# Layer normalisation's reciprocal root: exp(-ln/2) on ScalarE in place of a power on GpSimd

**Trace summary.** One profiled execution on the slowest core, in us unless ns is written; L12 is line 12 of the kernel. 1 busy time (PEld: TensorE's weight loads), 2 busy tenths in 40 slices (PEclk: granted clock), 3 DMA queues, 4 the chain that ended last, 5 costly groups with the idle time before them and its releaser, 6 DMA issues.

```text
span 411.2 us, 9802 instructions; the slowest of 8 cores (406.1 to 411.2 us)
## 1 busy us (share of the span) xinstructions
PE 320.1 (78%) x4102; PEld 265.0 (64%) x4102; DVE 243.3 (59%) x648; ACT 150.7 (37%) x348; POOL 48.4 (12%) x53
## 2 busy tenths in 40 slices
PE   0748886579999999897761899899786459997866
PEld 0436775569999998785651677776575346775755
DVE  4694444526545456555342888889356636987535
ACT  1403122004333433334011466656463102555560
POOL 4370100006740400000000000000000100000000
PEclk9985997869999999998896899999999586999998
DMA  7700005671400300000202000000000186000000
GB/s 171 263 1 2 0 21 142 159 181 41 103 4 14 91 3 2 2 2 12 68 1 57 21 3 2 2 2 4 2 0 2 38 153 118 2 4 2 0 2 27
DMA packets 19147, 17.67 MB, mean 43 GB/s; under 512 B 1184, under 2 KB 18080, under 8 KB 18464
## 3 DMA queue, kind: packets, MB, share of 16 engines
q1 hardware_dynamic: 19104, 17.05, 17.5%
HBM read 12.59 MB, written 4.46 MB: 41 GB/s over the span
## 4 chain that ended last, share of the span: by engine, by line
PE 57%; DVE 15%; ACT 10%; DMA 8%; issue 7%; POOL 1%; SPq 1%; POOLq 0%; DVEq 0%; ACTq 0%
PE SB L837 9%; PE MB L939 8%; PE SB L859 7%; PE SB L808 6%; ACT PT L1075 4%; PE SB L820 4%; DVE xn L1277 3%; DMA QH<-q_scratch 3%; DVE MX L1225 3%; ACT sq L1136 2%; PE TB L737 2%; PE TB L849 2%; DMA QO<-slots_q 2%; PE SB L812 2%; PE SB L745 2%
## 5 line engine op out<-in xcount | busy, mean ns | idle before, releaser
L1075 ACT ACTIVATE PT<-SB 128x512 f32<-128x512 f32 x156 | 84.9, 594 | 111.7 <-PE SB L859 111.5
L1225 DVE TENSOR_REDUCE MX<-SB 128x128 bf16<-128x512 f32 (+3 forms) x122 | 100.2, 825 | 23.5 <-PE SB L808 12.5
L1233 DVE TENSOR_REDUCE NM<-TB 128x2 bf16<-128x256 bf16 (+2 forms) x83 | 38.7, 467 | 34.5 <-PE TB L849 34.2
L859 PE MATMUL SB<-negident_b,NM 128*128 128x256 bf16 (+1 forms) x372 | 50.0, 263 | 9.0 <-DVE NM L1233 9.0
L808 PE MATMUL SB<-QO,KO 128*128 128x128 bf16 x368 | 35.2, 230 | 18.6 <-DMA KO<-slots_k 7.7
L837 PE MATMUL SB<-QH,W 128*128 128x128 f32 x320 | 48.9, 291 | 0.0
L720 POOL TENSOR_TENSOR rs<-var,minus_half 128x2 f32<-128x2 f32 x16 | 11.1, 691 | 277.9 <-DVE nhvar L1259 277.9
L808 PEld LDWEIGHTS SB<-QO,KO 128*128 128x128 bf16 x368 | 23.6, 102 | 31.3 <-issue 17.9
L859 PEld LDWEIGHTS SB<-negident_b,NM 128*128 128x128 bf16 x372 | 31.3, 99 | 16.3 <-DVE NM L1233 11.6
L737 PE MATMUL TB<-ident_b 128*128 128x128 bf16 x550 | 37.1, 229 | 5.8 <-POOL rs L720 5.8
L837 PEld LDWEIGHTS SB<-QH,W 128*128 128x128 f32 x320 | 41.5, 195 | 0.0
(11 more groups left out here) (211 smaller groups left out, 405.9 us busy)
## 6 DMA issues: line engine op xcount, KB each, us to landing
QH<-q_scratch SPq DMA_DIRECT2D x4, 1024.0 KB, 8.7
W<-packed_dram SPq DMA_DIRECT2D x1, 1874.0 KB, 16.0
PT<-packed_dram SPq DMA_DIRECT2D x1, 968.5 KB, 8.5
W<-packed_dram SPq DMA_DIRECT2D x1, 932.0 KB, 10.7
slots_k<-K SPq DMA_DIRECT2D x4, 192.0 KB, 4.5
slots_q<-Q SPq DMA_DIRECT2D x4, 192.0 KB, 3.1
KP<-slots_k SPq DMA_DIRECT2D x4, 192.0 KB
QP<-slots_q SPq DMA_DIRECT2D x4, 192.0 KB
```

The lines of the kernel that those rows point to most:

```text
L859: ins = pe.matmul(dst, NM[:, r, i:i + 1].broadcast_to([P, P]), negident_b[:, :].unsqueeze(1).broadcast_to([P, reps, P]), start=False, stop ...
L1075: act.activation(probs(a, 2 * it + hg)[:, t, h0:h0 + nh, i0:i0 + ni], slots(a, r)[:, t, :, :], ACT.Exp, scale=8.0 ** -0.5).then_inc(draine ...
L1225: ins = dve.tensor_reduce(dst, src, AX.X, ALU.max)
L1233: dve.tensor_reduce(NM[:, r, 0:q], TB[:, 0:P * q].rearrange("p (q j) -> p q j", q=q), AX.X, ALU.max).then_inc(rowmax_ready, 1)
```

**Old kernel.**

| what | value |
|---|---|
| time, median of 3 runs | 414.37 us (412.98 to 427.94) |
| profiled execution's own time, its span | 413.35 us, 411.2 us (slowest of 8 cores) |
| TensorE busy | 320.1 us, 78% |
| VectorE busy | 243.3 us, 59% |
| ScalarE busy | 150.7 us, 37% |
| GpSimd busy | 48.4 us, 12% |
| roots on GpSimd (L720) | 16, 11.1 us in all, 691 ns each |
| VectorE's waits for them | 10.5 us in 15 |
| chain that ended last | PE 57%, DVE 15%, ACT 10%, DMA 8%, issue 7%, POOL 1% |

**Reference program.**

```python
def _layernorm(x, axis=-1, eps=1e-05):
    m = jnp.mean(x, axis=axis, keepdims=True)
    v = jnp.var(x, axis=axis, keepdims=True)
    return (x - m) / jnp.sqrt(v + eps)

x = x + causal_attention(_layernorm(x))        # one head of 128
x = x + ternary_ffn(_layernorm(x))             # 512 hidden, squared ReLU, low-rank side path
x = x + relative_attention(_layernorm(x))      # 16 heads, relative positions
x = x + ternary_ffn(_layernorm(x))
x = x + full_attention(_layernorm(x))          # 16 heads
x = x + routed_adapter(_layernorm(x))          # 8 losses, argmin, one adapter
x = x + windowed_attention(_layernorm(x))      # 16 heads, window of 128
x = x + routed_adapter(_layernorm(x))
```

**Modification.** The root of each normalisation moves to ScalarE: Ln of (variance + eps), with eps as a bias column, then Exp of -0.5 times that, with a semaphore between the two. VectorE no longer makes var + eps; its step for -0.5 (var + eps) stays, and the root no longer waits for it. ScalarE's table set is loaded once by hand at the start. GpSimd loses the 16 powers; what it does otherwise is the same, in the same order.

```diff
-STEPS_DVE = {"rstd": 2, "newton": 1, ...
+STEPS_DVE = {"rstd": 1, "newton": 1, ...
...
         @block.gpsimd
             def prep(ev, n):
                 if n == 0:
-                    pool.memset(minus_half[:, :], -0.5)
-                    pool.memset(zero_col[:, :], 0.0)
+                    pool.memset(eps_col[:, :], EPS)
+                    pool.memset(zero_col[:, :], 0.0).then_inc(columns_set, 1)
                     pool.memset(VA[:, :, :], 1.0).then_inc(prep_step, 1)
...
-            def rstd(ev, p):
-
-                t = tiles(p)
-                if ev.c["rstd"] == 1:
-                    pool.wait_ge(prep_step, 1)
-                pool.wait_ge(dve_step, ev.c["dve"] - 1)
-                pool.tensor_tensor(rs0[:, t], var[:, t], minus_half[:, t], ALU.pow).then_inc(root_ready, 1)
...
         @block.scalar
         def _(act):
+            act.preload_act_table_set("natural_log_exp_and_others")
...
+            def rstd(ev, p):
+
+                t = tiles(p)
+                if ev.c["rstd"] == 1:
+                    act.wait_ge(columns_set, 1)
+                act.wait_ge(dve_step, ev.c["dve"] - ev.steps)
+                act.activation(logvar[:, t], mv[:, t, 1], ACT.Ln, bias=eps_col[:, :]).then_inc(logged, 1)
+                act.wait_ge(logged, ev.c["rstd"])
+                act.activation(rs0[:, t], logvar[:, t], ACT.Exp, scale=-0.5).then_inc(root_ready, 1)
...
         @block.vector
             def rstd(ev, p):
                 settle(ev)
                 t = tiles(p)
-                step(dve.tensor_scalar(var[:, t], mv[:, t, 1], EPS, None, ALU.add))
                 step(dve.tensor_scalar(nhvar[:, t], mv[:, t, 1], EPS, -0.5, ALU.add, ALU.mult))
```

More of the change, by code:

```diff
@@ L95 @@
 TILES = [hi - lo for lo, hi in PARTS]
-STEPS_DVE = {"rstd": 2, "newton": 1, "a_out": 1, "renorm": 1, "bias": 1, "total": 1, "select": 1, "mid": 1}
+STEPS_DVE = {"rstd": 1, "newton": 1, "a_out": 1, "renorm": 1, "bias": 1, "total": 1, "select": 1, "mid": 1}
 NEWTON, PICKS, RELCLIP, TERN_STEPS = 2, 5, 8, 8
@@ L454, in build @@
         fence = sb("fence", [P, 1])
-        var, nhvar, minus_half = sb("var", [P, NT]), sb("nhvar", [P, NT]), sb("minus_half", [P, NT])
+        logvar, nhvar, eps_col = sb("logvar", [P, NT]), sb("nhvar", [P, NT]), sb("eps_col", [P, 1])
         rs0, rs1 = sb("rs0", [P, NT]), sb("rs1", [P, NT])
@@ L507, in build @@
             "scores_ready", "colmax_ready", "colmax_turned", "rowmax_ready", "scores_shifted"))
+        columns_set, logged = sem("columns_set"), sem("logged")
         root_ready, normed, split, mid_ready, low_ready = (sem(n) for n in ("root_ready", "normed", "split", "mid_ready", "low_ready"))
@@ L712, in tern @@
                 ins.then_inc(tern_pool, 1)
-            def rstd(ev, p):
-                t = tiles(p)
-                if ev.c["rstd"] == 1:
-                    pool.wait_ge(prep_step, 1)
-                pool.wait_ge(dve_step, ev.c["dve"] - 1)
-                pool.tensor_tensor(rs0[:, t], var[:, t], minus_half[:, t], ALU.pow).then_inc(root_ready, 1)
-            walk({"prep": prep, "tern": tern, "rstd": rstd, "qh_mask": qh_mask})
+            walk({"prep": prep, "tern": tern, "qh_mask": qh_mask})
         @block.tensor
@@ L1140, in down @@
                 copy_out(ev, MID[0:AR, cols(p)], M(ev)[0:AR, 0:width(p)], ACT.Relu, bias=SEL[0:AR, 0, AR:DOWN])
-            walk({"magnitudes": magnitudes, "tern": tern, "shift": shift, "prep_fc": prep_fc, "prep_pr": prep_pr,
+            walk({"rstd": rstd, "magnitudes": magnitudes, "tern": tern, "shift": shift, "prep_fc": prep_fc, "prep_pr": prep_pr,
                   "prep_u": prep_u, "a_q": a_q, "a_k": a_k, "proj_q": proj_q, "proj_k": proj_k, "weigh": weigh, "unturn":
```

**Outcome.** New time over old: 0.9878, so faster.

| | time, median | ratio to the kernel before (95%) |
|---|---|---|
| before, first comparison | 413.16 us (6 runs) | |
| after, first comparison | 408.39 us (6 runs, 406.96 to 408.96) | 0.9878 (0.9845 to 0.9912) |
| before, second comparison | 413.11 us (34 runs) | |
| after, second comparison | 409.59 us (11 runs, 408.30 to 411.62) | 0.9926 (0.9899 to 0.9954) |

The change makes the kernel faster by 0.7 to 1.2%: 4.8 us between the medians of the first comparison, 3.5 us in the second, which has more runs. Either lies within 2%. One of the six runs before, 427.94 us, fell into a slower state that single executions enter whatever the kernel, and the ratio leaves it out; without it the median is 412.98 us. The ratios are estimated from the single runs and differ a little from the quotients of the medians (0.989 and 0.991). The profiled execution took 407.97 us, its span is 405.9 us.

The account below looks back on a forecast made before the run. The prediction took the kernel to be bound by chains that cross engines, each normalisation being one. Roots 2.4 us plus start 2.3 us made 4.7 us off 414.4: 409.7 us, range 406.5 to 413.5.

Parts of the forecast that it names:

- the start: GpSimd's memsets no longer behind its first two roots, so TensorE's first transposes wait for nothing there: 2.3 us gained.
- the chain of each normalisation: Roots moved to ScalarE: five layers at 0.5 us, two at 0.1, less 0.3, together 2.4 us gained.
- the way to the other side: Attention stages: ScalarE stands at a root until VectorE has aggregated, exponentials come late; 0.8 us at eight roots, 418 us.
- The shorter root: Aggregate to Newton step, 1.08 us before: Ln plus Exp at 0.5 us, a free ScalarE gives back 0.55 us.
- the two routing layers: ScalarE squares the first half's losses, 0.49 us each, so the root queues; 0.1 us gain counted in each layer.
- pushed ReLUs: Feed-forward layers: the two ScalarE operations push the other half's ReLUs by up to 0.4 us; 0.3 us taken off.
- Five layers at 0.5 us: Layers with a normalisation chain whose second half nothing hides, ScalarE free: 0.5 us gained in each of five.

**Why the prediction was right, and which of its steps were not.**

The prediction was 409.7 us, 4.7 us off 414.4, as the sum of two gains, one at the start and one in the chain of each normalisation. The measured medians are 408.39 and 409.59 us, 4.8 and 3.5 us off the kernel before. The time and the direction held; in the larger comparison the sum was 1.2 us too high. Its working has two loose ends: 1.08 less 0.5 us is 0.58, which was called 0.55 and then entered as 0.5, and the 418 us of the way to the other side comes out only if the roots' gain of 2.4 us is still taken off.

- **The main cause is a side effect.** GpSimd's large memsets no longer stand behind its two first roots: they start at 1.3 us instead of 7.9 and are through before VectorE scales. With only that moved, and every root still on GpSimd, the kernel took 411.18 us against 413.11 (ratio 0.9965, 0.9940 to 0.9990), and the mean over the cores fell by 1.85 us of the 3.0 us that the whole change gave in the same rounds. With the first two roots put back on GpSimd, so that the memsets stood behind them again, the changed kernel lost 2.8 of the 3.0 us. The prediction put the start at 2.3 us, from TensorE's 2.37 us of waiting ahead of its first transposes; at the first row maximum of the first attention, at 23 us, it was 2.0 to 2.3 us. The step was right. What sets TensorE's start now is the second load of weights: its first transposes come straight behind a product that waits for it.
- **The shorter root was over-sized.** It forecast 0.55 us a layer where ScalarE is free; the time from the aggregate (VectorE's last step of the statistics) to the Newton step went from 1.08 to 0.66 us, so 0.42. The logarithm takes 0.30 us, not the 0.19 of the smallest ScalarE row, the exponential 0.20, and the rest is three handovers. (The Trainium skill, "ScalarE: Activation LUTs", section "Table sets: the hidden batching unit", has ln and exp together in the set loaded here, at one load. The trace agrees: one load of 1.28 us at 0.73, before and after, and none later.)
- **The queue on ScalarE was seen in one place and missed in another.** In the two routing layers the prediction expected still 0.1 us of gain each; there the root waits behind a square of the losses, 1.24 us against 1.08, a loss of 0.16. Inside the relative attention it waits behind two exponentials: VectorE stands still 1.75 us and 0.3 us are lost there. The prediction's way to a slower kernel (0.8 us at each of eight roots) was the other way round: ScalarE standing at a root until VectorE has aggregated, with exponentials late behind it. At this root the traces do not show that: the aggregate was ready 4.5 us before ScalarE came to it. With those three roots back on GpSimd the stages recovered these losses, but the kernel as a whole was no faster (410.00 us against 409.59). The feared way did come true once, in the window attention: ScalarE stood idle for 1.45 us at a root and the exponentials behind it started 0.69 us late. The cause was a semaphore count that also covers a later VectorE step, not the aggregate. The 0.3 us put down for pushed ReLUs was not isolated.
- **The step from chain to end left out TensorE's clock.** Five layers at 0.5 us were added up as if the clock did not answer. Over all executions the mean granted clock was 0.929 before and 0.927 with the memsets alone moved, but 0.918 to 0.922 in every kernel with short roots on ScalarE. Between the Newton step at 65 us and the first row maxima of the relative attention the eight cores spent 12.2 and 10.2 us at 1.2 GHz on average in the two former, about 15 to 17 us in the four profiles of the latter. What TensorE did before: 25 dummy transposes, a stop until the root, 15 more; at that place the stop was 3.04 us with the root on GpSimd and 2.64 us with the short root. With the roots on ScalarE made slow again by two repeated exponentials (13 of the 16; the other three on GpSimd) the stop was 3.11 us, the stretch had 11.4 us at 1.2 GHz, the mean clock was 0.931, and the cores' mean lay 1.8 us under the kernel before; with the same roots quick it was 0.918 and 2.2 us. So 0.46 us at each of 13 roots was worth 0.4 us in all, give or take 0.8, where the prediction's count of five layers would make it 2.3.
- **How much of the forecast's error is the clock stays open.** Across the cores and executions of one kernel, a clock lower by 0.01 went with a span longer by 1.7 to 2.7 us (a straight line through each kernel's spans). By that the 0.008 that the change loses would be worth about 1.4 to 2.2 us, an estimate. But the mis-sized terms alone already bring the sum near the measurement: 2.2 us at the start, five roots at 0.42, less 0.16 twice, 0.3 in the relative attention and the 0.3 for ReLUs make 3.4 us, less some 0.2 to 1.1 for the late exponentials of the window attention, and the change gave 3.0 (mean of the cores) to 3.5 us (medians). Both cannot hold in full, so either more roots than five reach the end or the clock costs less than this line says.

The Trainium skill, "TensorE: Matmul & The Clock Gate", section "What's actually happening", says that the gate lets pulses through by how busy the engine has been lately, in a window that does not start with the kernel. The runs agree in kind: the same kernel had cores between 0.903 and 0.944 in the 45 executions of before. Why a shorter stop, with the same work, leaves the clock lower is not settled. The runs vary the latency and show the clock following it, and the records show that around the 2.64 us stop the clock fell earlier, by 1 to 2.5 us seen from the stop's end, and mostly stayed low longer. Whether the length of the stop or its moment decides that was not tried.

**What to carry to other kernels.**

An engine relieved of a small blocking task also starts everything queued behind it sooner: read its next instructions, and whom they stand in the way of, before costing the task itself. A short operation moved onto a busier in-order engine costs its place in that queue, so place it stage by stage (here 1.24 us instead of 1.08 where ScalarE was squaring losses). See too what its semaphore counts: a count over all steps of another engine can hold the in-order engine for a step that the operation does not need (0.69 us here). And where TensorE's clock moves during the kernel, add up latencies only to a nearby event; judge the end by the mean over cores and executions, beside the granted clock.

**What the runs showed of the hardware that was not expected.**

- A memset of GpSimd held even a VectorE operation of two elements a lane. After the change the tensor_scalar on 128x2 took 0.89 us beside the memset of QP and ended as that did, at 6.5; elsewhere it takes 0.16 to 0.17. The scalar_tensor_tensor on 128x1, with two or more operands in SBUF, was not held: its pair took 0.35 us beside a memset before the change (8.11 to 8.46, memset from 7.94 to 9.74; the memset's row has no input), as elsewhere. The Trainium skill, "SBUF — State Buffer", section "SBUF: two separate sides", states an exclusive lock between the two engines, for VectorE's two-port modes, and for two SBUF inputs only against a GpSimd operation that reads SBUF. The second half agrees with these rows; the first agrees if the small tensor_scalar runs in such a mode, which no row shows.
- GpSimd's root of 128x2 takes 0.69 us, ScalarE's two operations 0.53 from the first's start to the second's end. The larger part of the 0.4 us gained is that the root starts 0.03 us behind the aggregate and not 0.28, as it no longer waits for a VectorE operation.
- Two kernels with the same instructions on TensorE, the same memsets and the same engines for the roots had mean granted clocks of 0.918 and 0.931; in the code the repeated exponentials, and so the moment at which a 128x2 root arrives, were the only difference. They ran on two chips, on which the kernel before had 0.929 and 0.927.
